# The last twelve groups of a graph layer as three rounds of four, in a two-layer message-passing kernel

**Profiler page.** The page is one execution under the profiler, slowest core; times in us unless marked ns, Lnnn a source line. Parts: engine busy times, 40 slices in busy tenths (PEclk is TensorE's granted clock), DMA queues, the critical chain, the costliest instruction groups (busy, mean ns, idle before and its releaser), DMA issues. The chain is left out here.

```text
span 2283.4 us, 33759 instructions
## 1 busy us (share of the span) xinstructions
PE 1535.2 (67%) x8496; PEld 1049.0 (46%) x8496; DVE 1412.2 (62%) x4873; ACT 857.4 (38%) x2622; POOL 1634.6 (72%) x1710
## 2 busy tenths in 40 slices
PE   4145455454455545545656998888998988888986
PEld 4133343343333334333453655555555555555555
DVE  4355656555565655556685866666666666666665
ACT  5124334252433425243343443433343434333431
POOL 4677777777777777777256777777777777777773
PEclk9565666666666666667687988989888889999998
DMA  4222222222222222222115544444444444444443
GB/s 133 58 55 55 55 54 56 54 56 55 55 55 55 55 55 55 55 55 54 20 35 147 155 125 126 136 135 135 136 124 120 134 135 136 135 135 134 118 126 84
DMA packets 95457, 208.63 MB, mean 91 GB/s; under 512 B 30362, under 2 KB 58362, under 8 KB 85371
## 3 DMA queue, kind: packets, MB, share of 16 engines
q0 software_dynamic: 53248, 110.01, 20.2%
q1 hardware_dynamic: 41675, 97.35, 14.7%
q10 hardware_dynamic: 432, 0.13, 0.0%
HBM read 197.70 MB, written 9.67 MB: 91 GB/s over the span
## 5 line engine op out<-in xcount | busy, mean ns | idle before, releaser
L429 POOL DMA_INDIRECT rows<-table,index x832 | 788.2, 947 | 269.2 <-issue 243.8
L1014 POOL DMA_INDIRECT rows<-table,index x832 | 787.8, 947 | 260.2 <-issue 250.2
L529 DVE TENSOR_SCALAR onehot<-iota_row,dst_rel 128x128 f32<-128x128 f32 x832 | 250.8, 302 | 221.5 <-PE pair L641 191.5
L641 PE MATMUL pair<-onehot,rows 128*128 128x128 f32 x1664 | 345.5, 372 | 38.0 <-ACT rows L702 38.0
L702 ACT ACTIVATE rows<-rows,edge_w 128x32 f32<-128x32 f32 x1664 | 355.4, 314 | 0.0
L1090 ACT ACTIVATE msg<-pre 128x512 f32<-128x512 f32 x208 | 130.9, 630 | 593.6 <-DVE pre L1117 588.7
L534 DVE TENSOR_TENSOR acc<-acc,pair 128x256 f32 x832 | 349.0, 420 | 2.9 <-issue 1.4
L641 PEld LDWEIGHTS pair<-onehot,rows 128*128 128x128 f32 x1664 | 295.5, 267 | 113.8 <-ACT rows L702 79.6
L1129 DVE TENSOR_TENSOR acc<-acc,bank 128x128 f32 x832 | 238.7, 287 | 143.9 <-issue 42.5
L1064 PE MATMUL bank<-onehot,msg 128*128 128x128 f32 x1664 | 244.2, 294 | 107.9 <-ACT msg L1090 107.7
L1055 PEld LDWEIGHTS bank<-wn1b,ef 128*128 128x128 f32 x1664 | 238.7, 208 | 133.1 <-issue 102.4
(11 more groups left out here) (148 smaller groups left out, 1108.3 us busy)
## 6 DMA issues: line engine op xcount, KB each, us to landing
ts<-in_ts SPq DMA_DIRECT2D x52, 1024.0 KB
rows<-table,index POOLq DMA_INDIRECT x1664
ea<-in_ea_t SPq DMA_DIRECT2D x52, 512.0 KB, 5.6
table<-feat SPq DMA_DIRECT2D x7, 455.0 KB, 4.2
x_rows<-in_x SPq DMA_DIRECT2D x7, 448.0 KB, 6.6
table<-proj SPq DMA_DIRECT2D x12, 256.0 KB, 2.3
out<-x_rows SPq DMA_DIRECT2D x6, 448.0 KB, 3.2
dn<-in_dst_halo SPq DMA_DIRECT2D x25, 33.5 KB
```

The source lines that it names most:

```text
L429: gp.indirect_dma_start(rows0[:, g % RING, t, :], None, table1, bass.IndirectOffsetOnAxis(index[:, n:n + 1], 0)).then_inc(half_in[g % RING ...
L529: dve.tensor_scalar(onehot[:, n // TG % 2, n % TG, :], iota_row[:, :], dst_rel[:, n:n + 1], None, ALU.is_equal).then_inc(oh0, 1)
L641: last = pe.matmul(row_sums[g % 2][:, t * P:(t + 1) * P], rows0[:, g % RING, t, 0:CH], onehot[:, g % 2, t, :], start=True, stop=True)
L1014: gp.indirect_dma_start(rows[:, k, t, :], None, table2, bass.IndirectOffsetOnAxis(index[:, n:n + 1], 0)).then_inc(gathered[k], 16)
```

**Old kernel.**

| | before |
|---|---|
| time, median of 3 runs | 2284.55 us (2284.03 to 2287.59) |
| profiled execution: time, span | 2285.34 us, 2283.4 us |
| TensorE matmul busy | 1535.2 us (67%) |
| TensorE weight load busy | 1049.0 us (46%) |
| VectorE busy | 1412.2 us (62%) |
| ScalarE busy | 857.4 us (38%) |
| GpSimd busy | 1634.6 us (72%) |
| mean granted TensorE clock | 0.776 of full |

**Task.**

```python
x = nodes @ W + b_lin
sent, recvd = x[snd], x[rcv]
feat = jnp.concatenate([sent, recvd], axis=1).reshape(-1, H, 2 * C)
logits = jax.nn.leaky_relu(jnp.sum(feat * alpha, axis=-1), negative_slope=0.2)
seg_max = jax.ops.segment_max(logits, rcv, num_segments=n)
e = jnp.exp(logits - seg_max[rcv])
att = e / jax.ops.segment_sum(e, rcv, num_segments=n)[rcv]
msgs = att[:, :, None] * sent.reshape(-1, H, C)
out = jax.ops.segment_sum(msgs, rcv, num_segments=n).reshape(-1, H * C) + bias
```

**Modification.** The sizes of the rounds become 4, then 24 rounds of 8, then 4, 4 and 4. There are 28 rounds where there were 27, and so 28 chains. The last round's chain stood behind groups 3, 4, 5 and 6 of a round of 8; now all of its pieces stand behind group 3, the last one of a round of 4. The chain of the round of four before the last falls to the general case, which is not edited: logits behind group 1, row ends behind group 2, carries and weights behind group 3, the last of its round of 4.

```diff
-SPAN_SIZES = [HALF] + [RG] * (ROUNDS - 1) + [HALF]
+SPAN_SIZES = [HALF] + [RG] * (ROUNDS - 2) + [HALF] * 3
...
             def parts_after(r):

                 z = SPANS[r - 1][1]
-                return (3, 4, 5, 6) if r == TURNS - 1 else (z - 3, z - 2, z - 1, z - 1)
+                return (z - 1, z - 1, z - 1, z - 1) if r == TURNS - 1 else (z - 3, z - 2, z - 1, z - 1)
```

**Effect.** About level: a run takes 0.32% more time than it did.

The changed kernel takes 2291.73 us (median of 9 runs, 2290.05 to 2293.99) where the kernel before takes 2284.55 us (median of 9 runs, 2282.65 to 2287.59). The ratio is 1.0032 with a 95% interval of 1.0022 to 1.0042: slower by about 7 us.

What follows compares the result with a forecast made beforehand. Gathers were taken to pace most of the first layer, but rounds and chains of maxima its end, where the change acts. +19.3 - 4.4 - 3.1 = +11.8 us on 2284.55 gave 2296 us, range 2289 to 2301.

Steps and rivals of the forecast that it cites:

- The place: End of first layer: last gather landed at 1106.7 us, last addition at 1142.75 us; those 36 us are successive rounds and chains.
- The gain: VectorE's 4.42 us wait for logits whose rows come by a late gather should vanish: -4.4 us.
- The cost: Last round of eight becomes two rounds of four, each with its chain: 47.3 us for 28.0 us, +19.3 us.
- What comes back at the end: Last four groups summed 4.05 us after their scaling began, not 7.2 us, with no earlier group left: -3.1 us.
- The sum: Whole kernel: +19.3 - 4.4 - 3.1 = +11.8 us on 2284.55, about 2296 us, slower.
- The way it could have ended faster: Shorter chains hide waits under their round's groups; two rounds of four within 28.0 us: 2277 us; chance of faster 0.06.

**Why the time rose by 7 us, and not by 12.**

The main cause: at the end of the first layer VectorE waits for no gather any more, and there each round costs a start-up and a chain of its own. From the first scaling of group 196 to that of group 204 the changed kernel takes 22.50 + 23.20 = 45.70 us for the same eight groups that took 28.00 us as one round: +17.70 us. With the last two rounds of four merged into one of eight, and the last chain left as the change puts it, the kernel took 2282.37 us against 2291.73 us. With the last chain's pieces spread over the round again but the three rounds kept, it took 2291.48 us. With two rounds of four in the middle of the layer and the old end, it took 2284.08 us against 2285.16 us of the kernel before, and the interval of their ratio (0.9984 to 1.0003) contains 1: where the gathers set the pace, a further round cost nothing. With the old rounds and only the last chain's pieces moved behind the last group ahead of it, it took 2286.95 us, which the interval (0.9996 to 1.0015) doesn't tell from no change.

Why a round of four costs so much: four groups alone took 9.26 us at the end of the kernel before, and a round of four took 22.50 us. VectorE works through its program in order, and in each round it waits for TensorE's first sum (3.09 us), again for the second (2.19 us), and at the end for the next weights and factors (2.82 us). Further it does the penalties and scans themselves. A round of eight pays all of that once for eight groups.

The second of these waits is made by the chain itself. TensorE's program has the transposition of the penalties ahead of the second group's sum, and there TensorE waited 3.36 us for VectorE to make them (timeline of the changed kernel):

```profile
1098.22 0.27 PE L591 MATMUL bank<-ident,row_pen 34*1 34x34 f32 x2 [3.36 <-DVE row_pen L473]
```

In the last round of four, which has no chain behind it, VectorE's wait for the second sum was 0.20 us. What another place for that transposition would give was not run.

TensorE's granted clock is no separate cause. Over the first 6.2 us of the last round of eight in the kernel before, and of the first of the three rounds of four in the changed one, it was 0.50 (its lower level, 1.2 GHz), and in both the second group started 10.13 us after the scaling. In the next round of four the mean clock was lower (0.57 against 0.65), and the second group still started after 10.14 us.

The steps of the forecast:

- **The place: behind the last gather the rounds follow one another, so the layer's end moves. Right.** In the kernel before, GpSimd is busy for 4.33 us of the last 44.44 us, though its share of the whole span, 72%, is the highest of all engines. The Trainium skill's page "Perfetto Trace Analysis" says under "Optimization Strategy" that some kernels have several regimes in which the most-contended engine changes; the trace agrees, with 29.90 us of GpSimd work in the 39.65 us of the round of eight just ahead and 4.33 in the 44.44 after it. In the changed kernel GpSimd still worked on gathers for 9.30 us of the first round of four, but no engine's row there waits for them.
- **The gain: VectorE's wait for logits that hang on a late gather goes, -4.4 us. Right in kind, too small.** From the first scaling of group 188 to that of group 196 the changed kernel took 33.36 us where the kernel before took 39.65 us: -6.3 us. I had counted one row's wait of 4.42 us. A second wait hung on the same gather. VectorE's timeline of the kernel before has it two rows behind the scan that waited 4.42 us at 1086.39 us (start us, us, operation; in brackets the idle time before and what ended it):

```profile
1086.84 0.42 DVE L490 TENSOR_TENSOR_SCAN seg_max<-pen_b,fore 66x128 f32<-66x128 f32 x1
1088.86 0.29 DVE L529 TENSOR_SCALAR onehot<-iota_row,dst_rel 128x128 f32<-128x128 f32 x1 [1.61 <-PE pair L641]
```

  The 1.61 us stand under TensorE's name, but TensorE itself had been held: its sum of that group stands behind the transposition of the late logits in its program, and those logits waited for a gather (ScalarE, then TensorE):

```profile
1085.49 0.31 ACT L678 COPY lg_cols<-rows 128x64 f32<-128x64 f32 x1 [13.17 <-DMA rows<-table,index]
```

```profile
1085.86 0.42 PE L597 MATMUL bank<-ident,lg_cols 128*66 128x128 f32 x1 [7.95 <-ACT lg_cols L678]
```

  In the changed kernel both waits are gone; 4.42 + 1.61 = 6.03 of the 6.29 us.
- **The cost: two rounds of four with their chains, 47.3 us for 28.0 us, +19.3 us. Right in kind, too large.** Measured were 45.70 us, +17.7 us. In the second of the two rounds the second group started 10.14 us after the scaling (forecast 10.1) and the three groups took 6.95 us (forecast 6.9), but the chain took 6.11 us from its scan to the next scaling (1130.53 to 1136.64 us), not 7.3 us. The 7.3 us were the span from scan to scaling in the kernel before less two groups, and that span held the same 1.61 us of waiting; without it 5.7 us are left, near the 6.11 us of a chain with no group in it. The round with the pieces spread took 22.5 us, not 23. So one overlooked wait is behind the error of the gain (1.9 us) and most of that of the cost (some 1.1 of 1.6 us), both in the same direction.
- **What comes back at the end: the last four groups begin with nothing left over, -3.1 us. Right.** From their first scaling to the last addition 13.34 us, in place of 16.44 us.
- **The sum.** -6.3 + 17.7 - 3.1 = +8.3 us in the traces, from group 188 on; the medians differ by 7.2 us, an interval of 5.0 to 9.6 us (0.22% to 0.42% of 2284.55). The forecast of +11.8 us had the sign and the mechanism, and its time, 2296 us, was 4.3 us too high: the two mis-sized terms make 3.5 us, and the rest lies between the traces and the medians, inside the interval.
- **The way it could have ended faster: shorter chains hide their waits under the groups of their own round, and two rounds of four take no more than 28.0 us. It didn't happen.** Over half as many lines a whole chain takes 6.11 us, over all lines 6.71 us (1107.66 to 1114.37 us, with the last two rounds of four merged). So halving the lines took 0.60 us off a chain. That the rest is the hand-overs between the engines is how the rows read; no run varied their number.

**What to carry to other kernels.**

Ask for each stretch what its work waits for before rounds are cut smaller: where gathers set the pace, a further round was free, and where VectorE waited for none, a round of four cost 22.5 us for 9.3 us of groups. Smaller rounds pay where they take away a wait (6.3 us here), and the cheapest form took that wait away with no round more: one round of four, then one of eight at the end, 2282.37 us where the kernel before took 2285.16 us. When a wait is counted as a gain, look at the next few rows of the same engine for a second wait that hangs on the same event under another engine's name, and leave both out when the stretch is used as a measure of what work costs.

**What was unexpected.**

The part that no kernel here changes isn't of one length: from the first layer's last addition to the end of the span it took 2283.4 - 1142.75 = 1140.65 us in the profiled execution of the kernel before, 1138.82 us in that of the changed kernel, 1139.08 us with the last two rounds of four merged and 1144.59 us with the last chain's pieces spread. That is a spread of 5.8 us, most of the size of the effect in question, and what makes it was not followed up. Two single profiles can't be compared by their spans for a change of 0.3%; the stretch that the change touches, and the medians of several runs, can.
